# Loading an expert's token rows in one transfer instead of two

**Profiler page.** The page is one execution under the profiler, slowest core; times in us unless marked ns, Lnnn a source line. Parts: engine busy times, 40 slices in busy tenths (PEclk is TensorE's granted clock), DMA queues, the critical chain, the costliest instruction groups (busy, mean ns, idle before and its releaser), DMA issues.

```text
span 1454.0 us, 28705 instructions
## 1 busy us (share of the span) xinstructions
PE 1384.8 (95%) x10560; PEld 1023.6 (70%) x10560; DVE 858.9 (59%) x1788; ACT 600.4 (41%) x1268; POOL 434.6 (30%) x389
## 2 busy tenths in 40 slices
PE   7999999999999999999999999999999999999992
PEld 6677677786776877777677786776876766666661
DVE  5656646646666566366646646666466357666661
ACT  4444423324433243244323423433243247777771
POOL 4520005013201320150105013201020137788883
PEclk8999999999999999999999999999999999999996
DMA  7589602001100110020002001200000449999984
GB/s 238 160 232 128 84 1 78 14 23 45 47 1 22 39 54 1 26 79 11 10 13 78 14 22 45 57 1 22 4 24 1 139 113 213 225 222 227 217 197 91
DMA packets 123319, 116.99 MB, mean 80 GB/s; under 512 B 40829, under 2 KB 109113, under 8 KB 123209
## 3 DMA queue, kind: packets, MB, share of 16 engines
q1 hardware_dynamic: 106633, 97.91, 26.8%
q0 software_dynamic: 15696, 16.74, 6.7%
q10 hardware_dynamic: 880, 0.82, 0.2%
HBM read 82.79 MB, written 32.62 MB: 79 GB/s over the span
## 4 chain that ended last, share of the span: by engine, by line
PE 82%; DMA 5%; DVE 4%; issue 4%; ACT 3%; SPq 2%; POOL 1%; POOLq 0%; DVEq 0%; ACTq 0%
PE ps L1093 65%; PE ps L1194 9%; PE ps L1356 4%; DMA moe_sum<-eo,xe 3%; ACT probs L691 2%; PE ps L1329 1%; PE ps L1178 1%; DVE part_max L945 1%; POOL moe_sum L620 1%; DVE pt_lo L822 1%; DMA w_raw<-in_wk_t 1%; DMA x<-x_rows 1%; DVE q_lo L822 1%; PE ps L1118 1%; PE ps L1299 0%
## 5 line engine op out<-in xcount | busy, mean ns | idle before, releaser
L642 ACT ACTIVATE pt_hi<-ps 121x512 f16<-121x512 f32 (+1 forms) x312 | 170.7, 579 | 520.7 <-PE ps L1194 520.4
L1093 PE MATMUL ps<-pt_hi,c_hi 121*128 121x256 f16 (+1 forms) x1152 | 320.1, 278 | 1.6 <-DVE ut_lo L969 1.6
L1093 PE MATMUL ps<-pt_hi,c_lo 121*128 121x256 f16 (+1 forms) x1152 | 319.5, 277 | 0.0
L1093 PE MATMUL ps<-pt_lo,c_hi 121*128 121x256 bf16 (+1 forms) x1152 | 319.3, 277 | 0.0
L1093 PE MATMUL ps<-ct_hi,q_hi 128*128 128x512 f16 (+3 forms) x624 | 229.0, 367 | 7.4 <-ACT probs L691 4.2
L822 DVE TENSOR_TENSOR pt_lo<-ps,pt_hi 121x512 bf16<-121x512 f32 (+1 forms) x312 | 198.9, 664 | 61.1 <-ACT pt_hi L642 59.5
L1093 PE MATMUL ps<-ct_lo,q_hi 128*128 128x512 bf16 (+3 forms) x624 | 228.1, 366 | 0.0
L1093 PE MATMUL ps<-ct_hi,q_lo 128*128 128x512 f16 (+3 forms) x624 | 227.9, 365 | 0.0
L620 POOL DMA_INDIRECT moe_sum<-eo,xe x128 | 197.3, 1541 | 64.9 <-issue 30.0
L945 DVE TENSOR_REDUCE part_max<-ps 128x1 f32<-128x1024 f32 (+1 forms) x104 | 127.2, 1223 | 132.9 <-PE ps L1093 131.4
L566 POOL DMA_INDIRECT xn_rows<-row,scat_u x48 | 49.1, 1022 | 468.7 <-DVE scat_u L920 399.1
(11 more groups left out here) (168 smaller groups left out, 2411.7 us busy)
## 6 DMA issues: line engine op xcount, KB each, us to landing
wgu<-in_egu_t SPq DMA_DIRECT2D x64, 352.0 KB
raw<-in_ctx_cols SPq DMA_DIRECT2D x32, 361.0 KB
raw<-in_ctx_rows SPq DMA_DIRECT2D x40, 242.0 KB
xe<-xn_rows SPq DMA_DIRECT2D x64, 150.6 KB
xn_rows<-row SPq DMA_DIRECT2D x1, 9600.0 KB
wd<-in_ed_t SPq DMA_DIRECT2D x64, 88.0 KB
wd<-in_ed_t SPq DMA_DIRECT2D x64, 64.0 KB
xn_rows<-row SPq DMA_DIRECT2D x1, 2400.0 KB
```

The source lines that it names most:

```text
L642: nc.scalar.activation(dst, src, ACT.Copy, scale=scale).then_inc(s_hi, 1)
L1093: ins = nc.tensor.matmul(dst, l, r, start=first and n == 0, stop=last and n == len(steps) - 1)
```

**Timings so far.**

| what | before |
|---|---|
| median time | 1456.66 us |
| profiled execution, its own time | 1455.58 us |
| its span | 1454.0 us |
| mean granted TensorE clock | 0.986 |
| PE busy | 1384.8 us (95%) |
| DVE busy | 858.9 us (59%) |
| ACT busy | 600.4 us (41%) |
| POOL busy | 434.6 us (30%) |
| DMA packets, whole span | 123319, of them 40829 under 512 B |
| bytes moved | 116.99 MB |

**Task.**

```
x = x + tanh(g_xattn) * cross_attention(layernorm(x), ctx)      # 8 x 100 x 256, ctx 8 x 1444 x 256
h = layernorm(x).reshape(800, 256)
topk_w, topk_idx = top_k(softmax(h @ gate_w.T), 6)              # 64 experts
topk_w = topk_w / topk_w.sum(-1)
buf[e, slot] = h[token]                                         # 64 experts x 150 slots x 256
g, u = buf @ w_gate.T, buf @ w_up.T                             # 176 hidden values
eo = (silu(g) * u) @ w_down.T
y[token] += eo[e, slot] * weight                                # scatter-add
x = x + tanh(g_ffn) * (y + shared_swiglu(h))
```

**Change tried.** An expert's rows come by one transfer of whole rows (321 values, 1284 B a piece). Before, one transfer took the first 257 values of each row (1028 B) and a second one took the weights for the eight experts of this turn (8 values, 32 B). The tile `xe` grows from 265 to 321 values per row, PE waits for 16 instead of 32 semaphore counts per load, and ScalarE's scale is read at a column that depends on the expert's number.

```diff
--- before.py
+++ after.py
@@ -305,7 +305,7 @@
         wd = sb(ffn, "wd", [FA, NW, 2, D])
         wda_hi = sb(ffn, "wda_hi", [FA, NH, D], F16)
         wda_lo = sb(ffn, "wda_lo", [FA, NH, D], BF16)
-        xe = sb(ffn, "xe", [SP_, UN, SC, D + 1 + UN])
+        xe = sb(ffn, "xe", [SP_, UN, SC, RW])
         xet_hi = sb(ffn, "xet_hi", [128, 2, DC, CAP], F16)
         xet_lo = sb(ffn, "xet_lo", [128, 2, DC, CAP], BF16)
         act = sb(ffn, "act", [FA, 2, 2, CAP])
@@ -467,14 +467,11 @@
                 sp.dma_start(wd[FP:FA, k, 0], down[0:FA - FP, 1]).then_inc(s_we[k], 16)
                 sp.dma_start(wd[0:FB, k, 1], down[FA - FP:FP, 1]).then_inc(s_we[k], 16)
 
-            def expert_rows(e, k, turn, adds, fresh):
+            def expert_rows(e, k, adds, fresh):
                 if not fresh:
                     sp.wait_ge(s_add[k % 2], adds)
                 src = xn_rows[bass.ds(e * CAP, CAP), :].rearrange("(c p) d -> p c d", p=SP_)
-                sp.dma_start(xe[:, k, :, 0:D + 1], src[:, :, 0:D + 1]).then_inc(s_xe[k], 16)
-
-                sp.dma_start(xe[:, k, :, D + 1:D + 1 + UN],
-                             xn_rows[bass.ds(e * CAP, CAP), bass.ds(D + 1 + turn * UN, UN)].rearrange("(c p) d -> p c d", p=SP_)).then_inc(s_xe[k], 16)
+                sp.dma_start(xe[:, k], src).then_inc(s_xe[k], 16)
 
             for e in range(NW):
                 expert_weights(e, e, True)
@@ -483,11 +480,11 @@
             sp.dma_start(x1[0:S], x1_rows.rearrange("b s d -> s b d")).then_inc(s_res, 16)
             sp.wait_ge(s_scat, 16 * B * TOPK)
             for e in range(UN):
-                expert_rows(e, e, 0, None, True)
+                expert_rows(e, e, None, True)
             with sp.Fori(1, E // UN) as i:
                 for k in range(UN):
                     expert_weights(i * UN + k, k, False)
-                    expert_rows(i * UN + k, k, i, 16 * SC * ((i - 1) * (UN // 2) + k // 2 + 1), False)
+                    expert_rows(i * UN + k, k, 16 * SC * ((i - 1) * (UN // 2) + k // 2 + 1), False)
             for n in range(2):
                 sp.wait_ge(s_add[n], 16 * SC * (E // 2))
                 for half in range(2):
@@ -749,7 +746,7 @@
                     sc.wait_ge(s_add[k2], adds)
                 for h in range(SC):
                     ins = nc.scalar.activation(eo[:, k % NO, h], (ps[0:SP_, 2], yps[0:SP_])[k2][:, h * D:(h + 1) * D], ACT.Copy,
-                                               scale=xe[:, k, h, D + 1 + k:D + 2 + k])
+                                               scale=xe[:, k, h, bass.ds(D + 1 + e, 1)])
                 ins.then_inc(s_eo, 1)
 
             def turn(i, first, last):
@@ -1360,7 +1357,7 @@
                 for k in range(UN):
                     e = UN * i + k
                     if not (last and k == UN - 1):
-                        rows_in(e + 1, (k + 1) % UN, not (first and k == 0), 32 * (i + 1 + (k + 1) // UN))
+                        rows_in(e + 1, (k + 1) % UN, not (first and k == 0), 16 * (i + 1 + (k + 1) // UN))
                     up(e, k % NW, not (first and k < 2))
                     if not (first and k == 0):
                         down(e - 1, (k - 1) % NW, not (first and k < 3))
@@ -1368,7 +1365,7 @@
             for b in range(B // 2, B):
                 shared_down(b)
                 if b == B - 2:
-                    rows_in(0, 0, False, 32)
+                    rows_in(0, 0, False, 16)
             pe.wait_ge(s_shout, B)
             turn(0, True, False)
             with pe.Fori(1, E // UN - 1) as i:
```

**Estimate beforehand.** Transfers were taken to bound the experts' stretch at 3.85 us an expert, with TensorE and GpSimd next; 13 us saved over 52 experts plus about 1 us elsewhere gave 1442.5 us, range 1434 to 1453.

**Outcome.** New time over old: 1.013, so slower.

The changed kernel takes 1479.42 us (median of 15 runs, 1467.79 to 1488.88) beside 1463.77 us of the kernel before (15 runs, 1453.27 to 1468.62). The ratio is 1.013, with a 95% interval of 1.0101 to 1.0159: slower by a little over one per cent, where a gain was forecast. The profiled execution of the kernel before took 1455.58 us and that of the changed one 1479.42 us, so their spans, 1454.0 and 1477.8 us, lie further apart (23.8 us) than the medians (15.7 us). The forecast had started from the 3 runs then known, with a median of 1456.66 us.

What follows compares the result with a forecast made beforehand.

Steps and rivals of the forecast that it cites:

- this stretch waits on transfers: Experts' stretch, 1200 to 1400 us: full DMA engines set 3.85 us an expert, with a floor of about 3.5 us below.
- GpSimd's adds hold much the same pace: Experts' stretch: GpSimd's last adds end 3.55 us apart, close to the pace of the transfers.
- second floor: Experts' stretch: once transfers could go at 3.49 us, GpSimd's adds (3.55 us apart) bind, beside TensorE (3.53 us).
- the 3.6 us of the forecast: Experts' stretch: expected pace per expert after the change, about 3.6 us, with jitter remaining, down from 3.85 us.
- The price of 50 ns for a packet of 32 B: Second transfer's 150 pieces per expert: each estimated at 50 ns, mostly fixed cost, so 7.5 engine-us removed.
- 5.5 engine-us off per expert: DMA work per expert: 7.5 engine-us off and 2.0 on, net 5.5 of 58.3, allowing transfers alone 3.49 us.
- an estimated 2.0: Whole-row transfer: 224 B more on 150 packets, about 13 ns each, adds 2.0 engine-us per expert.
- 0.25 us off each of 52 experts: Experts' stretch: 0.25 us saved per expert times 52 experts is 13 us, all of it on the path.
- ScalarE's computed address: ScalarE's scale column: register address costs little; in the rival, two computations per expert cost perhaps 0.1 us for 64 experts.
- the rival by which transfers save nothing: Experts' loads: 32 B pieces cost hardly more than 13 ns, address computations add time, giving 1463 us; no separate chance given.

**Why the prediction was wrong.**

**What happened.** The kernel became slower, 1479.42 us for 1463.77 us, because the second transfer is missing. With a dummy second transfer of the same 150 pieces put back beside the whole rows, which nothing reads, the kernel took 1465.19 us (ratio 0.9998 to the kernel before). With one transfer of 1060 B pieces in place of 1284 B, and no second one, it took 1479.66 us. So the missing transfer costs the time, and the 224 added bytes don't. With a dummy of 8 pieces it took 1473.93 us: the issue alone is worth about half. The path goes through GpSimd: an expert's add waits until that of the expert two before has landed. Its idle time before adds, without the wait for ScalarE, rose from 44.7 to 56.4 us, and the whole run of adds from 243.9 to 256.2 us. Given four sums, so that no add waits for one two before, the changed kernel took 1446.70 us (reading back only two of them), its adds 234.0 us, and that idle time was 34.5 us.

**The step "this stretch waits on transfers", by which freed DMA time is saved time.** This was the step that failed first. The two main queues filled 94.8% of the 16 engines, and ScalarE waited 55.4 us for weights; both are true, and neither binds. With four sums the engines were 98.2% full and the kernel faster. With the weights issued two experts earlier, ScalarE's wait for them vanished, and the kernel took 1479.32 us, as without that edit. What bound was the wait of one add for the landing of another. It is small in the trace (14.7 us under its own label, and a part of what is labelled "issue"), but it stands on the engine whose adds followed each other for 244 us without once running out of work: from the tenth expert to the 61st each first add began 2.1 to 5.1 us after its rows were ready, and 3.0 to 6.9 us after the change.

**The step that GpSimd's adds hold much the same pace.** The prediction saw this, from adds ending 3.55 us apart, but took it as a second floor below the pace. Read from four landings near the end, that floor was also too low: over all 128 adds one took 1.54 us on average and left a gap of at least 0.30 us, which makes an estimated 3.7 us per expert with no wait at all. The real pace was 3.82 us, so the 3.6 us of the forecast lay below what GpSimd's adds alone took, whatever the transfers gave, and the waits held only some 8 us over 64 experts. GpSimd's pace held that of everything else, through the buffers that it frees: SyncE loads new rows only when the adds of eight experts before have landed.

**The price of 50 ns for a packet of 32 B, and so 5.5 engine-us off per expert.** Mis-sized. Between 1200 and 1420 us the trace has 8250 packets of 32 B, of 9.8 ns each on average, so the 150 of an expert took 1.5 engine-us, not 7.5. A packet of 1028 B took 59.0 ns and one of 1284 B, in the changed kernel, 75.1 ns, 2.4 engine-us more per expert, for an estimated 2.0. The sum over both queues is 57.9 engine-us per expert after 58.3: next to nothing saved. A packet's cost was taken for mostly fixed, and it goes nearly with its bytes. The Trainium skill, in "DMA: Bandwidth & Descriptors", section "Why small descriptors are slow (HBM only)", gives a fixed overhead of about 3 cycles per packet beside one per 32 bytes. The trace agrees in that the fixed part is small, at most the 9.8 ns that a packet of 32 B takes.

**The sum, 0.25 us off each of 52 experts.** In place of those 13 us stand 12.3 us lost over the adds in the profiled executions. The sum had no term for what the second transfer's issue did to SyncE's queue, and that is where the sign turned. The issues saved were no gain, since SyncE's queue wasn't what the others waited for. It waited 17.3 us for adds before and 64.3 us after, and what it gained, 0.5 us per expert, it spent in waits of up to 5.3 us, after which it issued two experts' loads at once. The rows' issues of the experts 16 to 59 came more than 4.5 us apart in 1 of 43 steps before and in 18 after. The adds landed on average as early as before (2.92 us after 2.95), but the latest tenth after 4.14 us instead of 3.57. That bunched loads delay the adds which run beside them was not tested by itself, but the changed kernel's trace shows the two together: where the load queue kept the engines 24% busy around an add (the third of the experts with the least), it landed after 2.12 us, where 71% (the third with the most), after 3.71 us. In the kernel before these thirds lie closer, at 48% and 70%, with 2.64 and 3.14 us. The dummy transfer of 150 pieces took the bunching away (1 long step) and with it the idle time (46.9 us), and the one of 8 pieces brought both halfway (8 long steps, 49.7 us). By which arbitration a load delays an add was not measured. The Trainium skill, in the same page, section "Queues, rings and completion order", says that each DMA engine takes turns between its queues at packet granularity; no run here shows that.

**ScalarE's computed address**, priced at up to 0.1 us on the path in the rival by which transfers save nothing, costs nothing that shows: the kernel with the dummy transfer has it and is as fast as the kernel before. That rival was right that a packet of 32 B is cheap. Its 1463 us came from the address, and the loss came from elsewhere.

**What stays open.** About half of the loss goes with a lower granted clock, and what lowers it isn't shown. The changed kernel's 15 executions took 1479.6 us on average at a mean clock of 0.972, and 26 of the kernel before, from another set of runs, 1465.5 us at 0.980. Among the executions at 0.974 to 0.980 the two took 1475.4 and 1468.5 us, 7 us apart. The three other kernels with two sums and no second transfer had mean clocks of 0.971 to 0.974, and the one with the dummy transfer 0.982, so the transfer brings this part back too. In the profiled execution of the changed kernel it is 11.5 us ahead of the first add, while TensorE's clock was at 1.2 GHz from 1174.1 to 1198.0 us. This began 1.7 us before the first transfer that the change touches was issued. It is also in the profiled executions of the kernels with the 1060 B pieces and with the dummy of 8 pieces (first add at 1203.6 us in both), and not in the other four changed ones (1189.4 to 1192.1 us), of which three have a single transfer per expert. TensorE's idle stretch just ahead was 2.70, 3.98 and 3.95 us where the clock fell and up to 2.94 us where it stayed. Nine transposes in that idle place gave 1478.27 us, no better. The lower clock among the experts (17 us at 1.2 GHz between 1249 and 1352 us, in three pieces) isn't what held the adds in that execution: from the tenth expert to the 61st they started 3.0 us or more after their rows were ready.

**What to carry to other kernels.**

Look for the engine that never runs out of work and ask what its own small waits are, however full the DMA queues and however large another engine's wait for a load: here 8 us of waits on the one serial chain of adds weighed more than 55 us of waits for weights. Removing a transfer from a queue isn't always a gain, because its issue may be what spaces the others; look at the steps between issues before and after, not only at their mean. A small packet's price has to be read from the trace's packets of that size before it is put into a sum.

**What the runs showed of the hardware.**

- A packet of 32 B took 9.8 ns and one of 1028 B 59.0 ns, on engines that were about 95% busy, and one of 1284 B 75.1 ns, on engines about 87% busy: time goes nearly with bytes.
- The adds land on average equally late whether the loads come evenly or in pairs (2.95 and 2.92 us), and only the spread changes (latest 4.21 and 5.10 us). With the load queue at 24% of the engines an add landed after 2.12 us, with 71% after 3.71 us.
- An add into DRAM that waits for an earlier one's landing started 0.80 us behind that landing; with four sums in place of two no add waited, and the run of adds took 234.0 us instead of 256.2.
- TensorE's clock fell to its lower level for 23.9 us behind 2.70 us of idleness in one execution and stayed up behind 2.80 and 2.94 us at the same place in two others; over the 15 executions of the changed kernel, time and mean granted clock go together, from 1467.79 us at 0.980 to 1488.88 us at 0.963.
